# A vision transformer block on 8 cores: the same instructions in another static order on every engine

**Trace summary.** One profiled execution on the slowest core, in us unless ns is written; L12 is line 12 of the kernel. 1 busy time (PEld: TensorE's weight loads), 2 busy tenths in 40 slices (PEclk: granted clock), 3 DMA queues, 4 the chain that ended last, 5 costly groups with the idle time before them and its releaser, 6 DMA issues.

```text
span 593.7 us, 12277 instructions; the slowest of 8 cores (592.1 to 593.7 us)
## 1 busy us (share of the span) xinstructions
PE 556.3 (94%) x3894; PEld 479.0 (81%) x3894; DVE 380.7 (64%) x1289; ACT 415.1 (70%) x1248; POOL 261.3 (44%) x240
## 2 busy tenths in 40 slices
PE   5876889999999999999999999999999999999686
PEld 5865778888899877987899778988898888977565
DVE  1735667866586657655785657676676668658741
ACT  3336846897678667797858867788768778885382
POOL 3006433733382427532562326433472348446341
PEclk9886899999999999999999999999999999999798
DMA  8799430040004000040003100030000000000000
GB/s 157 143 127 188 120 81 2 1 81 2 1 2 84 10 1 2 2 92 1 1 2 75 18 2 1 11 81 2 2 2 12 2 1 1 11 2 2 10 2 12
DMA packets 26721, 19.95 MB, mean 34 GB/s; under 512 B 10694, under 2 KB 26075, under 8 KB 26465
## 3 DMA queue, kind: packets, MB, share of 16 engines
q1 hardware_dynamic: 26657, 19.17, 16.3%
HBM read 17.75 MB, written 1.41 MB: 32 GB/s over the span
## 4 chain that ended last, share of the span: by engine, by line
PE 78%; ACT 6%; SPq 5%; DVE 4%; issue 3%; POOL 3%; DMA 1%; POOLq 0%; ACTq 0%; DVEq 0%
PE bank_q L1388 18%; PE bank_t L1527 9%; PE bank_q L1459 7%; PE bank_c L1542 7%; PE bank_s L1516 6%; PE bank_s L1505 6%; PE bank_c L1553 6%; PE bank_q L1366 5%; PE bank_q L1477 5%; PE bank_q L1395 5%; PE bank_q L1468 3%; ACT prob L1655 2%; ACT ximg L1692 1%; DMA late<-in_L_ffn_wg_w 1%; SPq L1244 1%
## 5 line engine op out<-in xcount | busy, mean ns | idle before, releaser
L2108 POOL TENSOR_TENSOR prob<-prob,rec 99x394 f32<-99x394 f32 x160 | 146.8, 922 | 214.6 <-DVE rec L2003 135.3
L1664 ACT ACTIVATE probt<-bank_t 99x396 f32<-99x396 f32 x160 | 77.5, 500 | 31.5 <-PE bank_t L1527 26.9
L1655 ACT ACTIVATE prob<-bank_s,negmax 99x197 f32<-99x197 f32 x192 | 79.5, 426 | 19.2 <-DVE negmax L1989 16.8
L2102 POOL TENSOR_TENSOR ss<-ss,eps_pow 99x12 f32<-99x12 f32 x32 | 73.8, 2313 | 43.2 <-DVE ss L1900 43.0
L1527 PEld LDWEIGHTS bank_t<-ident,prob 99*99 99x99 f32 x640 | 73.1, 168 | 15.5 <-issue 6.8
L1527 PE MATMUL bank_t<-ident,prob 99*99 99x99 f32 x640 | 81.9, 257 | 3.8 <-POOL prob L2108 3.8
L1989 DVE TENSOR_REDUCE negmax<-bank_s 99x2 f32<-99x394 f32 x96 | 51.7, 564 | 31.9 <-PE bank_s L1516 29.1
L1655 ACT ACTIVATE prob<-prob,negmax 99x197 f32<-99x197 f32 x128 | 57.4, 451 | 11.4 <-DVE negmax L1985 10.0
L1979 DVE CUSTOM_DVE_ANT_0 prob<-bank_s,dist 99x197 f32<-99x197 f32 x128 | 41.4, 360 | 22.6 <-PE bank_s L1505 10.8
L1642 ACT ACTIVATE late<-bank_q,aff 128x198 f32<-128x198 f32 x96 | 44.5, 521 | 14.8 <-PE bank_q L1468 14.2
L1542 PE MATMUL bank_c<-probt,values 99*96 99x198 f32 (+1 forms) x256 | 53.9, 335 | 0.7 <-ACT probt L1664 0.6
(11 more groups left out here) (143 smaller groups left out, 1265.3 us busy)
## 6 DMA issues: line engine op xcount, KB each, us to landing
ximg<-in_x SPq DMA_DIRECT2D x24, 196.0 KB, 4.1
ximg<-in_x SPq DMA_DIRECT2D x24, 189.0 KB, 4.9
qk<-in_L_ffn_qkv_w SPq DMA_DIRECT2D x1, 1152.0 KB, 12.1
dist<-dist_ext SPq DMA_DIRECT2D x7, 148.0 KB, 7.2
bqk<-in_L_ffn_qkv_b SPq DMA_DIRECT2D x1, 594.0 KB
out<-h1b SPq DMA_DIRECT2D x8, 74.2 KB
out<-h1b SPq DMA_DIRECT2D x8, 73.5 KB
dist<-in_L_tok_W SPq DMA_DIRECT2D x2, 288.0 KB, 3.9
```

Of the source, the lines that this page charges most:

```text
L1655: ins = nc.scalar.activation(prob[n % 4][:, r, 0:SEQ], a, ACT.Exp, bias=negmax[n % 4][:, r:r + 1], accum_out=psumr[n % 4][:, r:r + 1])
L1664: nc.scalar.activation(probt[n % PROBTS][:, :, :].rearrange("p a n -> p (a n)"), bank_t[n % BANKS_T][0:ROWS, 0:2 * COLS], ACT.Copy).then_i ...
L2102: nc.gpsimd.tensor_tensor(b, a, eps_pow[0:ROWS, 0:n], ALU.pow).then_inc(done, 1)
L2108: nc.gpsimd.tensor_tensor(pr, pr, rec[n % 4][:, :].unsqueeze(2).to_broadcast([ROWS, TILES, SEQ]), ALU.mult).then_inc(s_prob, 1)
```

**Starting point.**

| | before |
|---|---|
| median of 3 runs | 598.19 us (595.53 to 650.17) |
| the profiled execution's own time | 595.55 us |
| span of the profiled core | 593.7 us |
| spans of the eight cores | 592.1 to 593.7 us |
| TensorE matmul busy | 556.3 us (94%) |
| ScalarE busy | 415.1 us (70%) |
| VectorE busy | 380.7 us (64%) |
| GpSimd busy | 261.3 us (44%) |
| share of TensorE in the chain that ended last | 78% |
| granted clock of the cores, mean | 0.965 to 0.971 |

**Computes.**

```python
h = tok(x, W, b, class_token, pos_embed)                       # [64, 197, 192]
xn = layernorm(h)
q, k, v = xn @ w_q, xn @ w_k, xn @ w_v                         # 8 heads of 96
attn = softmax(q @ k.T * 96 ** -0.5 + pos_bias)
h = h + (attn @ v) @ w_o
xn = layernorm(h)
q, k, v = split(xn @ qkv_w + qkv_b)                            # 12 heads of 64
q, k = layernorm(q, q_norm_w, q_norm_b), layernorm(k, k_norm_w, k_norm_b)
o = softmax(q * 64 ** -0.5 @ k.T) @ v
gates = [w0[0] * 2 * softmax(xn @ wg1_w),                      # 2 shared heads
         w0[1] * 2 * top2_of(softmax(xn @ wg_w))]              # 10 routed heads
h = h + (gates * o) @ proj_w + proj_b                          # w0 = 2 * softmax(xn @ wg0_w)
```

**Patch.** Nearly every number of the order tables is replaced; no function, bank, buffer, shape, count of warm-up matmuls or instruction differs. Neighbouring items change places in all five lists (TensorE, ScalarE, VectorE, GpSimd and the queue of SyncE) and in all images. [...] The core of the diff, cut:

```diff
-A_AT = [-3.041, -0.771, 0.273, 1.83, 2.687, 4.799, 4.831, 6.098]
+A_AT = [-3.491, -0.925, -0.179, 1.434, 2.361, 4.519, 4.631, 5.789]
...
 FILLS_AT = {
-    "tok": [-179.346, -147.076],
-    "x1t": [-91.579],
-    "v1": [-64.832, -55.452, -51.426, -47.062],
-    "qk1": [-24.783, -19.408, -14.224, -7.88, -1.387, 1.377],
+    "tok": [-210.535, -156.846],
+    "x1t": [-87.697],
+    "v1": [-63.632, -61.567, -49.506, -46.564],
+    "qk1": [-33.944, -13.631, -9.846, -5.216, -1.653, 1.321],
...
 FILLS_AT_OF = {
...
     LAST: {
...
-        "v2": [30.546, 38.106, 57.599, 74.885],
-        "ft": [61.427, 64.233, 68.771, 79.442, 85.483, 89.918],
-        "proj": [164.071, 184.92],
+        "v2": [32.489, 45.963, 66.389, 82.949],
+        "ft": [68.885, 71.917, 77.158, 86.21, 93.497, 101.216],
+        "proj": [197.805, 218.165],
...
 HEADS_ON_POOL_OF = {
...
     ('f', 2): {
-        "scale": [2.468, 3.698, 2.581, 3.739, 3.042, 3.749, 1.965, 2.962, 3.131, 3.865, 3.566, 3.582],
+        "scale": [3.436, 5.341, 3.739, 4.911, 3.796, 4.945, 3.161, 4.157, 4.199, 4.903, 4.611, 4.628],
...
 ACT_AT = {
-    "v_copy": [-61.983, -35.629],
-    "split_hi1": [-87.287],
-    "qk_copy": [-34.444, -30.569, -21.156, -11.06, -7.661, 0.901],
+    "v_copy": [-49.161, -31.342],
+    "split_hi1": [-100.761],
+    "qk_copy": [-34.533, -27.392, -18.919, -7.506, -2.571, -0.272],
...
 DVE_AT = {
-    "new_h": [-186.204, -179.682],
-    "normalise1": [-152.729],
-    "split_lo1": [-132.464],
-    "v_copy": [-98.221, -96.784],
+    "new_h": [-198.822, -169.761],
+    "normalise1": [-169.656],
+    "split_lo1": [-130.371],
+    "v_copy": [-84.884, -61.307],
...
 PE_ONCE = {
-    "project_first": [292.286],
-    "warm_up2": [-138.279],
-    "turn_rel": [-128.398],
-    "warm_up3": [-64.901],
+    "project_first": [309.234],
+    "warm_up2": [-119.154],
+    "turn_rel": [-92.689],
+    "warm_up3": [-64.742],
 }
 ACT_ONCE = {
-    "w1_high": [-104.695, -83.456, -72.315],
-    "w2_high": [-28.28, -14.408, 3.876, 10.437],
+    "w1_high": [-115.877, -72.685, -62.016],
+    "w2_high": [-21.092, -14.247, 4.941, 10.564],
 }
 DVE_ONCE = {
-    "sum_distances": [-191.398, -154.767],
-    "extend_distances": [-139.194],
-    "w1_low": [-159.389, -117.626, -105.973],
+    "sum_distances": [-223.305, -162.903],
+    "extend_distances": [-138.057],
+    "w1_low": [-175.129, -118.859, -116.092],
...
 SP_ONCE = {
...
-    "load_bqk": [23.52],
-    "load_wo": [25.446],
-    "load_biases": [14.375],
-    "load_wp": [25.823],
+    "load_bqk": [0.872],
+    "load_wo": [29.724],
+    "load_biases": [22.149],
+    "load_wp": [49.096],
 }
```

More of the change, by code:

```diff
@@ L129 @@
 FILLS_AT = {
-    "tok": [-179.346, -147.076],
-    "x1t": [-91.579],
-    "v1": [-64.832, -55.452, -51.426, -47.062],
-    "qk1": [-24.783, -19.408, -14.224, -7.88, -1.387, 1.377],
[L134 to L139, removed]
+    "tok": [-210.535, -156.846],
+    "x1t": [-87.697],
+    "v1": [-63.632, -61.567, -49.506, -46.564],
+    "qk1": [-33.944, -13.631, -9.846, -5.216, -1.653, 1.321],
+    "out": [14.915, 14.997],
+    "x2t": [17.206],
+    "qk2": [18.038, 18.113, 18.321, 19.63, 19.915, 21.524],
+    "v2": [20.871, 21.851, 29.348, 30.555],
+    "ft": [27.709, 27.743, 29.98, 30.707, 34.014, 36.804],
+    "proj": [45.281, 45.472],
 }
@@ L190 @@
-    5: {
[L191 to L200, removed]
-    },
-    6: {
[L203 to L212, removed]
+        "tok": [-11.412, -10.798],
@@ new lines @@
+        "x1t": [-6.671],
+        "v1": [-4.846, -4.103, -3.507, -3.336],
+        "qk1": [-2.221, -1.197, 0.615, 1.444, 2.489, 3.985],
+        "out": [13.105, 15.684],
+        "x2t": [19.403],
+        "qk2": [20.049, 20.264, 20.917, 21.682, 22.422, 23.083],
+        "v2": [21.949, 24.121, 30.398, 32.205],
+        "ft": [26.529, 26.881, 28.645, 32.262, 34.613, 36.533],
+        "proj": [45.368, 48.683],
+    },
+    2: {
+        "tok": [-15.021, -11.813],
+        "x1t": [-7.061],
+        "v1": [-6.466, -4.173, -1.443, -0.109],
+        "qk1": [-1.28, 0.524, 1.602, 2.823, 3.602, 4.777],
+        "out": [13.698, 14.564],
+        "x2t": [18.607],
+        "qk2": [19.046, 19.284, 19.541, 21.116, 21.781, 23.111],
+        "v2": [21.528, 23.907, 29.835, 33.216],
+        "ft": [27.089, 28.39, 30.242, 31.159, 34.174, 34.971],
+        "proj": [46.152, 46.491],
+    },
@@ new lines @@
+    3: {
+        "tok": [-13.172, -11.53],
+        "x1t": [-6.809],
+        "v1": [-5.176, -2.412, -2.399, -1.35],
+        "qk1": [-0.667, 0.033, 1.239, 2.842, 5.07, 6.289],
+        "out": [14.131, 16.395],
+        "x2t": [18.377],
+        "qk2": [19.564, 19.634, 19.75, 21.87, 22.55, 22.982],
+        "v2": [23.664, 23.766, 27.965, 31.562],
+        "ft": [27.067, 28.475, 29.635, 33.723, 34.561, 35.755],
+        "proj": [44.683, 45.456],
+    },
+    4: {
+        "tok": [-13.223, -11.923],
+        "x1t": [-6.241],
+        "v1": [-5.356, -2.811, -2.757, -2.592],
+        "qk1": [-1.355, -0.055, 1.53, 2.918, 3.928, 5.505],
+        "out": [13.487, 14.19],
+        "x2t": [16.894],
+        "qk2": [17.561, 19.709, 20.499, 21.393, 21.762, 22.453],
+        "v2": [23.468, 24.092, 27.615, 32.369],
+        "ft": [26.779, 28.01, 29.525, 31.368, 35.684, 36.475],
+        "proj": [45.607, 48.805],
+    },
@@ new lines @@
+    5: {
+        "tok": [-13.783, -9.907],
+        "x1t": [-5.677],
+        "v1": [-3.717, -3.207, -2.948, -2.367],
+        "qk1": [-1.123, 0.277, 0.704, 3.594, 4.538, 6.096],
+        "out": [13.648, 14.474],
+        "x2t": [18.249],
+        "qk2": [19.682, 20.804, 20.948, 20.977, 21.684, 23.293],
+        "v2": [23.381, 24.487, 30.882, 32.121],
+        "ft": [26.642, 27.447, 31.386, 32.543, 34.611, 35.916],
+        "proj": [45.909, 51.075],
+    },
+    6: {
+        "tok": [-11.718, -10.609],
+        "x1t": [-7.216],
+        "v1": [-3.892, -3.128, -2.681, -2.189],
+        "qk1": [-3.596, -0.579, 0.41, 2.22, 2.857, 3.398],
+        "out": [13.416, 13.507],
+        "x2t": [17.172],
+        "qk2": [18.289, 18.609, 19.217, 20.239, 20.305, 20.667],
+        "v2": [20.704, 23.153, 30.152, 33.746],
+        "ft": [28.95, 30.967, 31.174, 34.599, 38.815, 40.236],
+        "proj": [69.329, 73.643],
@@ L213 @@
     },
     LAST: {
[L215 to L221, removed]
-        "v2": [30.546, 38.106, 57.599, 74.885],
-        "ft": [61.427, 64.233, 68.771, 79.442, 85.483, 89.918],
-        "proj": [164.071, 184.92],
+        "tok": [-15.15, -10.183],
@@ L225 @@
+        "x1t": [-6.043],
+        "v1": [-4.509, -3.288, -3.254, -1.651],
+        "qk1": [-2.036, -0.99, -0.171, 1.731, 3.071, 5.716],
+        "out": [15.919, 16.364],
+        "x2t": [21.239],
+        "qk2": [23.625, 23.731, 25.255, 26.963, 27.514, 37.918],
+        "v2": [32.489, 45.963, 66.389, 82.949],
+        "ft": [68.885, 71.917, 77.158, 86.21, 93.497, 101.216],
+        "proj": [197.805, 218.165],
     },
@@ L229 @@
 HEADS_ON_PE = {
-    "a": {"turn_p": 3.684, "mix": 4.602, "score": -0.022},
-    "f": {"turn_p": 2.665, "mix": 4.502, "score": 0.409},
+    "a": {"turn_p": 3.61, "mix": 4.842, "score": -1.067},
+    "f": {"turn_p": 4.623, "mix": 4.424, "score": 0.711},
 }
@@ L253 @@
+        "mix": [3.782, 4.933, 5.146, 4.622, 5.465, 5.574, 5.268, 4.714],
+        "score": [-0.158, 0.068, -0.036, -0.382, 0.895, 0.754, 1.366, 0.689],
     },
     ('a', 4): {
-        "turn_p": [3.153, 3.488, 4.276, 3.399, 3.592, 3.126, 3.222, 4.303],
-        "mix": [4.748, 5.052, 4.611, 5.669, 5.432, 5.411, 5.531, 5.12],
-        "score": [0.377, 0.35, 0.752, 0.371, 0.059, 1.251, -0.014, 0.891],
+        "turn_p": [2.711, 3.322, 3.491, 3.222, 3.426, 2.924, 3.297, 4.379],
+        "mix": [4.943, 5.385, 5.004, 5.672, 5.557, 5.516, 5.636, 5.202],
@@ L258 @@
+        "score": [0.352, 0.326, 0.727, 0.346, 0.445, 1.024, 0.053, 0.939],
     },
     ('a', 5): {
-        "turn_p": [2.897, 2.771, 3.104, 3.365, 3.759, 2.466, 4.007, 3.145],
-        "mix": [3.997, 4.896, 4.209, 4.873, 3.98, 4.914, 5.428, 5.747],
-        "score": [-0.351, -0.064, 0.715, 0.111, 0.387, 0.524, 0.862, 0.141],
+        "turn_p": [3.142, 3.306, 3.127, 3.61, 3.828, 2.48, 3.995, 3.404],
+        "mix": [4.076, 5.011, 4.448, 4.901, 4.074, 4.942, 5.456, 5.775],
+        "score": [-0.308, -0.14, 0.568, 0.154, 0.504, 0.567, 0.86, 1.01],
@@ L271 @@
[L271 to L272 removed]
+        "turn_p": [3.461, 3.415, 3.346, 2.993, 3.861, 5.428, 4.565, 4.605],
+        "mix": [6.095, 6.019, 5.488, 4.932, 5.682, 7.188, 6.148, 6.951],
+        "score": [-0.122, -0.678, -1.597, -1.739, 0.202, 0.539, 0.677, 1.334],
     },
     ('f', 0): {
[L275 removed]
@@ L313 @@
+        "mix": [16.201, 4.424, 15.412, 4.424, 16.772, 4.424, 25.843, 4.424, 22.755, 4.424, 22.292, 4.424],
+        "score": [-4.586, 0.711, -5.596, 0.711, 0.178, 0.711, -3.401, 0.711, -6.425, 0.711, -0.381, 0.711],
     },
@@ new lines @@
+        "split_hi1": [-9.676],
+        "qk_copy": [-6.443, -5.265, -2.124, -0.869, 2.632, 4.364],
+        "x_thirds": [-15.692],
```

(180 more changed lines are left out.)

651 lines of the change are left out of this document (227 added, 424 removed).

**Forecast.** The prediction took TensorE to bound the kernel: from the profiled 595.55 us it took 4 us for the ends (opening 1, tail 2, clock 1) and added 2 us for middle gaps, giving about 593.5 us, range 587 to 602.

**After the run.** Slower: a run takes 0.7% more time than it did.

The new order takes 601.13 us (median of 8 runs, 599.37 to 646.47) against 596.12 us of the old one on the same chip (8 runs, 595.25 to 650.17). The ratio is 1.007, with an interval of 1.0055 to 1.0086: slower by about 4.2 us of 596. The executions near 650 us, which both kernels have, are not part of the ratio.

The account below looks back on a forecast made before the run.

Parts of the forecast that it names:

- TensorE bounds the kernel: From 100 to 530 us TensorE is busy 425.98 of 430 us, so at most 4.0 us of idle time can go.
- The opening gains 1 us: First 100 us, TensorE idle 21.0 us: its sequence stays up to the first heads, ScalarE and VectorE preparations move; 1 us credited.
- ScalarE as well below TensorE: Between 100 and 530 us ScalarE, like VectorE and GpSimd, was said to be busy well below TensorE.
- New small gaps in the middle cost 2 us: Saturated middle, 100 to 530 us: the old order leaves almost no gaps to fill, so new small gaps add 2 us.
- The tail gains 2 us: Last 64 us, TensorE idle 12.7 us: other places for the last image's fills may hide some; 2 us credited.
- A fuller stream recovers 1 us of clock: Both ends, clock 0.88 and 0.89: at most 9.5 and 5.6 us of slow running; a fuller stream may recover 1 us.
- the clock drops in two of the images: Part of the strongest opposite case, with about 48 gaps of 0.3 us: 612 us; slower by over 2% had chance 0.07.

**Why the change was slower by 0.7%, and not faster.**

The outcome is a loss of 7.3 us in the first 320 us, of which the rest of the run gives about half back. With the new order up to 320 us and the old one behind, the kernel took 603.98 us, 7.3 us more than the kernel before; with the parts exchanged it took 593.02 us, 3.8 us less. (A lag, below, is how much later than in the kernel before the item at the same place of TensorE's list starts, as the median of the eight cores.)

The main cause of the loss is two places in ScalarE's list where a copy that frees a bank, the buffer that TensorE writes a result into, stands behind something that makes it late. Near 65 us two copies of a context (a head's values mixed by its probabilities) stand behind exponentials whose maxima come only at 64.07 us; ScalarE waits 1.10 us for them, and TensorE waits 1.66 us for the bank before it can mix head 3. Near 280 us a copy of 0.49 us that empties a projection bank stands behind 2.31 us of copies for the next image, and a Q/K projection starts 0.97 us late. With these two blocks of seven and eight items alone put back to the old order, and all else left new, the kernel took 597.31 us against 596.5 us of the kernel before: a ratio of 1.0013 instead of 1.007, or 3.4 of the 4.2 us. TensorE's lag at 320 us fell by 3.8 us, from 7.3 to 3.5. The remaining 3.5 us hardly show in the time because the second half of the new order gives about as much back: in this kernel the lag is 2.0 us at 530 us and 0.0 at the last image's projection. They come from several smaller places. One is known: with two items of VectorE near the start put back alone, the lag at 320 us was 6.4 us instead of 7.3, and the kernel took 599.19 us, 2.3 us above the kernel before instead of 4.2.

The steps of the prediction, one by one:

1. *TensorE bounds the kernel, and from 100 to 530 us only 4.0 us of idle time can be won.* Held. TensorE's work stayed at 556.1 us, and a loss made in the opening was found again, unchanged, at the end: with the new order for the first 95 us only, items came 3.8 us late at 97 us and 3.9 us late at 530 us, and the kernel took 600.24 us, slower by 3.7 us.

2. *The opening gains 1 us, since TensorE's own sequence up to the first heads stays and only preparations change places.* This step failed, and with it the sign of the sum: instead of a gain of 1 us the opening lost 2.9 us by 97 us. The preparations did some harm: TensorE's wait for the summed distances grew from 0.8 to 5.8 us on the slowest core. Other waits shrank, such as the one ahead of the first Q/K projection, from 4.9 to 1.7 us, and at 59 us the lag was 0.0. With the two VectorE items behind that wait put back it was -1.5 us at 59 us and 2.0 instead of 2.9 at 97 us. The greater part of the loss arose at the first heads, behind the preparations that the prediction looked at: one stretch of TensorE's list from 59 us on, of nine items, took 8.3 to 9.6 us instead of 5.9 to 7.2, and 5.9 to 6.9 with the two ScalarE blocks put back. It was caused on an engine that is only 69% busy in the profile. The prediction named ScalarE as well below TensorE and gave the order of its items at the heads no price at all. The profile's line "PE bank_c ... <- ACT ctx" showed the danger only after the change; what could be read before was that the banks of contexts, and part of those of the projections, are emptied by ScalarE, in list order.

3. *New small gaps in the middle cost 2 us.* The mechanism was right, its size too small and its place too even. Between 97 and 320 us the lag grew by 4.4 us, of which 1.1 us belongs to the misplaced copy near 280 us (the lag that the two blocks explain grows from 2.7 us at 97 us to 3.8 at 320). The other 3.3 us are spread over several waits of up to 1.1 us for ScalarE, VectorE and GpSimd, which were not tried one by one. From 320 to 530 us, on the other hand, the new order won 1.5 us back (0.6 us with the old order ahead of it, where the kernel doesn't come in late). The net was 2.9 us instead of 2.

4. *The tail gains 2 us by other places for the last image's work.* The gain is there, but about half of what it was taken for. The lag fell by 1.9 us between 530 us and the last image's projection, and part of this is the clock. Between cores with the same mean clock there, 0.88, the tail took 58.0 to 58.2 us before and 56.9 to 57.1 after, so the order itself gained about 1 us. With the old order up to 320 us and the new one behind, the whole kernel took 593.02 us, a ratio of 0.9936, clock included. The two exchanged halves, -3.8 and +7.3 us, add up to 3.5 us, near the 4.2 us of the whole.

5. *A fuller stream recovers 1 us of clock.* It did so in the tail and not in the opening. In the tail of the profiled executions five of eight cores had a mean clock of 0.83 before, and their tails took 58.7 to 59.4 us, about 1 us more than the three at 0.88; after, seven had 0.88 and one 1.00. It is not this one execution alone: over the executions counted in the ratios the mean granted clock of the cores was 0.967 in the kernel before and 0.964 to 0.965 in the two with the old order behind 320 or 95 us, but 0.970 to 0.973 in the five kernels with the new tail. That it is a fuller stream which raises it was not shown. In the first 100 us the clock was 0.88 to 0.93 before and 0.88 to 0.90 after, so nothing was recovered there. In the middle it was 1.00 in both, so the clock drops in two of the images, by which the prediction thought 612 us possible, didn't come either. This agrees with the Trainium skill, page "TensorE: Matmul & The Clock Gate", section "What's actually happening", by which the clock follows how busy TensorE has been: the rows show it at full clock in the middle, where TensorE hardly pauses, and below it at both ends, where it does. One core of after, though, kept the full clock through the tail with no fewer pauses than the others (below).

The sum was -1 (opening), -2 (tail), -1 (clock) and +2 (middle), -2 us in all. Measured were +2.9 by 97 us, +2.9 in the middle and -1.9 in the tail, clock included, +3.9 us in all. Of the error of 5.9 us, 3.9 are the opening, 0.9 the middle, and 1.1 the tail and the clock together. Of the 3.9 us, 2.7 go with the one block of ScalarE near 65 us.

A reader could take from this that ScalarE's old order is simply better. It isn't: with all of ScalarE's list up to 320 us put back and the other engines left new, the kernel took 604.07 us (1.0139), slower than with the whole change.

**What to carry to other kernels.**

In a static list that an engine takes in order, look first at the items that free a buffer of the saturated engine: a bank-emptying copy of 0.3 to 0.5 us behind an item that isn't ready, or behind a ready one of 2.3 us that nobody needs yet, delayed the saturated engine here, however idle the other one was in the mean. In the case near 65 us the saturated engine's list also had two users of such buffers side by side, where the old one had other work between them; that part was not tried alone. What was lost before the saturated stretch was carried through it one to one, so compare the start of the same item in both traces along the run, and test the stretch where the lag steps; the largest wait in a sum of waits (5.8 us here) was worth 1 to 2 us, and one of 1.7 us came with a loss of nearly 3. Parts of an order split by time added up to within 1 us of the whole, whereas one engine's list taken back alone cost 4.1 us where putting back two of its blocks gained 3.4. And where the clock isn't full, compare the tails of cores with the same clock before crediting a difference to the order.

**What the hardware showed beside this.**

A tiny VectorE instruction can last ten times as long beside GpSimd. Core 3 of after, VectorE first, then GpSimd:

```profile
62.38 1.66 DVE L1986 TENSOR_SCALAR negmax<-negmax 99x2 f32<-99x2 f32 x1
...
64.63 0.17 DVE L1986 TENSOR_SCALAR negmax<-negmax 99x2 f32<-99x2 f32 x1
...
62.55 1.47 POOL L2118 TENSOR_TENSOR qk<-qk,setup_mean 128x768 f32<-128x768 f32 x1
```

The same operation on the same two columns takes 0.17 us alone and 1.66 us beside GpSimd's set-up operation; it ends at 64.04 us, with GpSimd's end at 64.02. This agrees with the Trainium skill, page "SBUF — State Buffer", section "Who interferes with whom", by which VectorE and GpSimd share a pair of ports as an exclusive lock, tensor_scalar is one of the operations that can need it, and the loser blocks for the whole instruction. These are the maxima that ScalarE waited for until 64.07 us in the first of the two cases: 1.49 us earlier (1.66 - 0.17, an estimate) they would have been there before ScalarE was free, and its wait of 1.10 us would have been gone. But it is not a difference between the two orders. Before has such an operation of 1.79 us at 61.09 us, and there too ScalarE stands still ahead of a context copy, for 1.39 us; TensorE has the scores of two heads to do in the meantime, so it doesn't wait. And with the two ScalarE blocks put back it is longer still, but neither ScalarE nor TensorE waits for it:

```profile
60.31 2.10 DVE L2357 TENSOR_SCALAR negmax<-negmax 99x2 f32<-99x2 f32 x1
```

So the slow operation made the wait, and the order of ScalarE's list made it cost time. No kernel was run with GpSimd's operation moved.

The clock of the tail can differ between cores that run the same program, and it is worth more than the whole change. In the profiled execution of after, core 2 had a granted clock of 0.99 from 530 to 600 us, against 0.89 on core 7, and was done after 590.9 us, 4.4 us before the next core and 7.3 before the last. The same stretch on core 2 and then on core 7:

```profile
530.00:600.00 70.00, 49.24 (x372) 37.17 (x370) 35.68 (x108) 37.09 (x126) 25.83 (x24) 0.99 0.02 5
530.00:600.00 70.00, 57.31 (x396) 43.38 (x394) 37.71 (x117) 38.80 (x130) 27.42 (x26) 0.89 0.02 5
```

The time that TensorE takes for the same last 53 items (605 to 658), worked out from the starts, follows the clock:

| mean granted clock of these items | before | after |
|---|---|---|
| 0.83 | 58.7 to 59.4 us, 5 cores | |
| 0.88 | 58.0 to 58.2 us, 3 cores | 56.9 to 57.1 us, 7 cores |
| 1.00 | | 52.4 us, 1 core |

So the low clock of 0.88 costs the tail about 4.6 us. Two more cores of other kernels had 1.00 there, one with the old order up to 320 us and one with all of ScalarE's list up to 320 us put back, and took 52.4 us too. Since the metric is the slowest of eight cores, a single such core gives nothing. Core 2 paused no less than core 7: its TensorE was idle for 11.7 us of its 60.9 us from 530 us on, that of core 7 for 10.9 of 68.2. What made it different stays open.
